# Two attention layers, a low-rank feed-forward and a routed feed-forward in one kernel: the loop written out, and turned scores and bias moved to TensorE

## What was changed

The program is written out: no loop, and each engine has its own list of calls, in which work of different pairs is interleaved (pairs 0 and 1 first, then 2 and 3). In layer 0 the bias and mask are put into PSUM by TensorE ahead of the score products, from a bf16 table with three parts of the bias and the mask. The scores are then worked plain (for the maximum) and turned (for the exponential) in both layers, with stacks of two times 64 rows. Parts of queries and keys are subtracted in PSUM by TensorE. The feed-forward's second product goes through its rank of 32. The combine weights go to HBM and come back spread by transfers, GpSimd multiplies by them, for the last pair with VectorE beside it and in two halves. Inputs are packed into fewer transfers, issued in an order written by hand from SyncE, ScalarE and GpSimd.

```diff
...
@@ setup and rings @@
-rel_d = nc.dram_tensor("rel_bias_scratch", (HEADS, REL + 1), F32, kind="Internal").ap()
+comb_d = nc.dram_tensor("combine_scratch", (2, EXPERTS * TOK), F32, kind="Internal").ap()
+rel_d = nc.dram_tensor("rel_bias_scratch", (3, HEADS, REL + 1), BF16, kind="Internal").ap()
...
+DOWN_ORDER = (UNITS, 0, 1, 2, 3)
+BESIDE = (1, 3)
...
@@ SyncE @@
+    def store_windows():
+        freed(sp, "rel")
+        sp.dma_start(rel_d.rearrange("n h j -> h n j"), relp).then_inc(sem("rel_stored"), 16)
+    def load_windows():
+        sp.wait_ge(sem("rel_stored"), 16)
+        for n in range(3):
+            src = bass.AP(tensor=rel_d.tensor, offset=n * HEADS * (REL + 1),
+                          ap=[[1, 32], [REL + 1, HEADS], [1, WIN]])
+            sp.dma_start(wins[32 * n:32 * n + 32], src).then_inc(sem("wins_in"), 16)
...
+    def max_rows(l, p, b):
+        freed(sp, f"n{l}{p}{b}")
+        freed(sp, f"S{l}{p}{b}1")
+        w = p % 2
+        sp.dma_start(stacks[f"Q{l}{w}"][MAX_ROW::8, :, b * SEQ:(b + 1) * SEQ], nmT[:, l, w, b])\
+          .then_inc(sem(f"max{l}{w}{b}_in"), 16)
+    def store_weights(p):
+        freed(sp, f"ct{p}")
+        sp.dma_start(comb_d[p % 2].rearrange("(e t) -> e t", e=EXPERTS), combT[:, p % 2]).then_inc(sem("comb_stored"), 16)
+    def spread_weights(p):
+        w = p % 2
+        sp.wait_ge(sem("comb_stored"), 16 * (p + 1))
+        if p >= 2:
+            sp.wait_ge(sem("weighted"), UNITS * (p - 1))
+        if p < PAIRS - 1:
+            for k in range(2):
+                spread(w, k, 0, ECH).then_inc(sem(f"spread{w}_in"), 16)
+        else:
+            for n in range(2):
+                for k in range(2):
+                    spread(w, k, n * UNITS, UNITS).then_inc(sem(f"spread_last{n}_in"), 16)
+    def spread(w, k, c, chunks):
+        src = bass.AP(tensor=comb_d.tensor, offset=((w * 2 + k) * ECH + c) * TOK, ap=[[0, 64], [1, chunks * TOK]])
+        return sp.dma_start(cbS[64 * k:64 * k + 64, w, c:c + chunks].rearrange("s c t -> s (c t)"), src)
...
+    load_ctx(0, 1)
+    load(rel_in, rel_in_d, "rel")
+    fixed_rows(0, 0)
+    load_ctx(1, 4)
+    load_x(1, 4)
+    stack("K", 0, 0, 0)
+    store_windows()
+    stack("K", 1, 0, 0)
+    stack("K", 2, 0, 0)
+    load_windows()
+    load(second[:], second_d, "second")
+    stack("Q", 1, 0, 0)
+    stack("Q", 2, 0, 0)
+    stack("Q", 0, 0, 0)
+    fixed_rows(1, 0)
+    stack("K", 1, 1, 0)
+    load(rowb[:], rows_d.partition_broadcast(128), "rows")
+    stack("Q", 0, 0, 1)
...
@@ GpSimd @@
-    def less_least(b, i):
-
-        for c in range(4):
-            h = slice(4 * c, 4 * c + 4)
-            after(pool, f"mx0{b}", i, c + 1, 4)
-            pool.tensor_tensor(es[:, b, h], es[:, b, h], mx[:, 0, b, h].unsqueeze(2).broadcast_to([128, 4, SEQ]),
-                               ALU.subtract).then_inc(sem(f"less0{b}"), 1)
-
+    def split_max(l, p, b):
+        w = p % 2
+        freed(pool, f"S{l}{p}{b}1")
+        to = nm[:, l, w, b].rearrange("p (hh d c j) -> p d c hh j", hh=2, d=8, c=2)
+        src, rest = mx[:, l, w, b], mr[:, l, b]
+        pool.tensor_copy(to[:, 0], src).then_inc(sem(f"max_top{l}"), 1)
+        pool.wait_ge(sem(f"max_top{l}"), 2 * p + b + 1)
+        pool.tensor_tensor(rest, src, to[:, 0], ALU.subtract).then_inc(sem(f"max_rest{l}"), 1)
+        pool.wait_ge(sem(f"max_rest{l}"), 2 * p + b + 1)
+        pool.tensor_copy(to[:, 1], rest).then_inc(sem(f"max_mid{l}"), 1)
+        pool.wait_ge(sem(f"max_mid{l}"), 2 * p + b + 1)
+        pool.tensor_tensor(to[:, 2], rest, to[:, 1], ALU.subtract).then_inc(sem(f"max_split{l}"), 1)
+    def weigh(p, u):
+        if p == PAIRS - 1:
+            pool.wait_ge(sem(f"spread_last{u // 2}_in"), 32)
+        elif u == 0:
+            pool.wait_ge(sem(f"spread{p % 2}_in"), 32 * (p // 2 + 1))
+        freed(pool, f"g{p}{u}")
+        h = at(f"h{p}{u}")
+        pool.tensor_tensor(h[:].rearrange("p (c t) -> p c t", c=2), h[:].rearrange("p (c t) -> p c t", c=2),
+                           cbS[:, p % 2, 2 * u:2 * u + 2], ALU.mult).then_inc(sem("weighted"), 1)
...
@@ ScalarE @@
-        act.activation(es[:, b, h], es[:, b, h], ACT.Exp, scale=-1.0).then_inc(sem(f"p0{b}"), 1)
-        free(act.activation(pt[:, 0, b, 4 * c:4 * c + 4, :], src[:], ACT.Copy), "t", f"T0{b}{c}", i)
+    def weights(l, p, b, c):
+        use = f"T{l}{p}{b}{c}"
+        src = read(act, use)
...
+        free(act.activation(at(f"p{l}{p}{b}{c}")[:].rearrange("p a j q -> p a (j q)"), src[:], ACT.Exp), use)
...
@@ VectorE @@
-    def row_max0(b, i):
-
-        def least(c):
-            freed(dve, "s", f"S0{b}{c}", i)
-            dve.tensor_reduce(mx[:, 0, b, 4 * c:4 * c + 4], es[:, b, 4 * c:4 * c + 4], AX.X, ALU.min)\
-               .then_inc(sem(f"mx0{b}"), 1)
-
-        for c in range(4):
-            src = read(dve, "s", f"S0{b}{c}", i)
-            free(dve.tensor_tensor(es[:, b, 4 * c:4 * c + 4], src[:].rearrange("p (h k) -> p h k", h=4),
-                                   biasq[:, 2 * c:2 * c + 2].rearrange("p a b k -> p (a b) k"), ALU.add),
-                 "s", f"S0{b}{c}", i)
-            if c:
-                least(c - 1)
-        least(3)
-
-    def row_max1(b, p, turn):
+    def row_max(l, p, b, c):
+        use = f"S{l}{p}{b}{c}"
+        src = read(dve, use)
+        free(dve.tensor_reduce(mx[:, l, p % 2, b, c].rearrange("p a j -> p (a j)"),
+                               src[:].rearrange("p a (j k) -> p (a j) k", j=4), AX.X, ALU.max), use)
+    def weigh(p, u):
+        dve.wait_ge(sem(f"spread_last{u // 2}_in"), 32)
+        freed(dve, f"g{p}{u}")
+        h = at(f"h{p}{u}")
+        dve.tensor_tensor(h[:].rearrange("p (c t) -> p c t", c=2), h[:].rearrange("p (c t) -> p c t", c=2),
+                          cbS[:, p % 2, 2 * u:2 * u + 2], ALU.mult).then_inc(sem("weighted_beside"), 1)
...
@@ TensorE @@
-    def turn_weights0(b, cs, i):
-
-        for c in cs:
-            after(pe, f"p0{b}", i, c + 1, 4)
-            dst = fill(pe, "t", f"T0{b}{c}", i)
-            for s in range(4):
-                ins = pe.transpose(dst[:, s * SEQ:(s + 1) * SEQ], es[:, b, 4 * c + s], ident[:])
-            filled(ins, "t", f"T0{b}{c}", i)
-
-    def spread(c, turn):
-
-        dst = fill(pe, "t", f"cb{c}", turn)
-        filled(pe.matmul(dst[:, 0:TOK], expsel[:, c], combT[:], start=True, stop=True), "t", f"cb{c}", turn)
+    def less_part(t, n, l, p):
+        pe.wait_ge(sem(f"{t}{('top', 'mid')[n]}{l}"), p + 1)
+        if n == 0 and l == 0 and p == 0:
+            pe.wait_ge(sem("first_in"), 16)
+        pe.matmul(at(f"{t}{l}{p}")[:, 0:TOK], negib, parts(t, l, p)[:, n], start=False, stop=True,
+                  skip_group_check=True).then_inc(sem(f"{t}{('less', 'rest')[n]}{l}"), 1)
+    def score_bias(t, p, b, c):
+        if p == 0 and b == 0:
+            if c == 0:
+                pe.wait_ge(sem(f"mask_{t}_in"), 16)
+            copies_ready(pe, t, c)
+        dst = fill(pe, f"{t}0{p}{b}{c}")
+        for hh in range(2):
+            h = HALF * hh + 4 * c
+            for g in range(4):
+                pe.matmul(dst[32 * g:32 * g + 32, hh], stack4, bias[t][:, g, h:h + 4],
+                          start=True, stop=False, skip_group_check=True)
+    def products(dst, left, right, l, b, c):
+        tok = slice(b * SEQ, (b + 1) * SEQ)
+        for j in range(4):
+            for hh in range(2):
+                r = slice(64 * hh, 64 * hh + 64)
+                ins = pe.matmul(dst[:, hh, j * SEQ:(j + 1) * SEQ], left[r, 4 * c + j, tok], right[r, 4 * c + j, tok],
+                                start=(l == 1), stop=True, skip_group_check=True)
+        return ins
+    def scores(l, p, b, c):
+        w = p % 2
+        q, k = stacks[f"Q{l}{w}"], stacks[f"K{l}{w}"]
+        use = f"S{l}{p}{b}{c}"
+        if b == 0 and c == 0:
+            pe.wait_ge(sem(f"stack_K{l}{w}_in"), stack_count("K", l, p))
+            pe.wait_ge(sem(f"stack_Q{l}{w}_in"), stack_count("Q", l, p))
+        dst = at(use) if l == 0 else fill(pe, use)
+        filled(products(dst, q, k, l, b, c), use)
+    def turned(l, p, b, c):
+        w = p % 2
+        use = f"T{l}{p}{b}{c}"
+        dst = at(use) if l == 0 else fill(pe, use)
+        if c == 0:
+            pe.wait_ge(sem(f"max{l}{w}{b}_in"), 16 * (p // 2 + 1))
+        filled(products(dst, stacks[f"K{l}{w}"], stacks[f"Q{l}{w}"], l, b, c), use)
+    def context(l, p, b, c):
+        use = f"C{l}{p}{b}"
+        if l == 0 and b == 0 and c == 0:
+            freed(pe, f"v{p}")
+        freed(pe, f"T{l}{p}{b}{c}")
+        dst = fill(pe, use) if c == 0 else at(use)
+        pt = at(f"p{l}{p}{b}{c}")
+        for hh in range(2):
+            for j in range(4):
+                out = dst[32 * j:32 * j + 32, 0:TOK].rearrange("p (qb a i) -> p qb a i", a=2, i=32)[:, :, hh]
+                ins = pe.matmul(out, va[:, p % 2, b, l, 4 * hh + j, 16 * c:16 * c + 32], pt[:, hh, j],
+                                start=(c == 0 and hh == 0), stop=(c == 1), skip_group_check=True)
```

(279 more changed lines are left out.)

2055 lines of the change are left out of this document (1085 added, 970 removed), and 25 rows, old and new, of the table SLOTS.

## The program it belongs to

```python
def attention(x, ctx, Wq, bq, Wk, bk, Wv, bv, Wo, bo, bias=None, mask=None):   # 16 heads of 8
    Q, K, V = heads(x, Wq, bq), heads(ctx, Wk, bk), heads(ctx, Wv, bv)
    energy = einsum('bhqd,bhkd->bhqk', Q, K) / sqrt(8)
    if bias is not None:
        energy = where(mask, finfo.min, energy + bias)       # rpe_table[bucket(k - q)] of each head
    return merge(einsum('bhqk,bhkd->bhqd', softmax(energy), V)) @ Wo + bo

def moe(x):
    scores = sigmoid(l2norm(x) @ l2norm(gate_w).T)           # 16 experts
    combine = top 8 of scores, divided by their sum, else 0
    g, u = x @ w_gate[e], x @ w_up[e]                        # 16 experts x 64 hidden
    routed = sum_e combine[e] * ((silu(g) * u) @ w_down[e])
    return routed + (silu(x @ sw_gate) * (x @ sw_up)) @ sw_down

x = x + attention(layernorm(x), ctx, ..., bias, mask)        # layer 0
x = x + (gelu(layernorm(x) @ U1 @ V1 + b1) @ U2) @ V2 + b2
x = x + attention(layernorm(x), ctx, ...)                    # layer 1
x = x + moe(layernorm(x))
```

## Where the time went without the edit

| what | value |
|---|---|
| median of 3 runs | 290.1 us (289.87 to 290.55) |
| profiled execution | 289.99 us, span 288.2 us, 4710 instructions |
| mean granted TensorE clock | 0.858 |
| busy TensorE matmul / weight load | 206.6 us (72%) / 152.5 us (53%) |
| busy VectorE / ScalarE / GpSimd | 173.8 / 128.0 / 82.8 us |
| GpSimd takes the extreme away (L412) | 33.3 us, 32 of 1053 ns |
| VectorE adds the bias (L720) | 21.2 us, 32 of 684 ns |
| ScalarE exponential, then copy of the turned weights, layer 0 (L538, L543) | 19.0 + 18.3 us |
| TensorE spreads combine weights (L1114) | 8.4 us, 32 |
| TensorE, second product of the feed-forward (L1083) | 8.1 us, 64 |

### One profiled run, no edit

The page is one execution under the profiler, slowest core; times in us unless marked ns, Lnnn a source line. Parts: engine busy times, 40 slices in busy tenths (PEclk is TensorE's granted clock), DMA queues, the critical chain, the costliest instruction groups (busy, mean ns, idle before and its releaser), DMA issues. The chain is left out here.

```text
span 288.2 us, 4710 instructions
## 1 busy us (share of the span) xinstructions
PE 206.6 (72%) x1541; PEld 152.5 (53%) x1541; DVE 173.8 (60%) x509; ACT 128.0 (44%) x272; POOL 82.8 (29%) x110
## 2 busy tenths in 40 slices
PE   2812779545878777967878688597886978682996
PEld 1511556334557556645667466365674855261783
DVE  4646884238885855488867644767566254815642
ACT  2510565425676491335783923363736422341420
POOL 1402672437155321132453313231511021001000
PEclk9965597795899999968999999956898979786699
DMA  4562811203001210120013201100010002000000
GB/s 121 153 174 71 272 41 41 70 24 93 3 4 41 72 50 4 48 64 0 3 32 77 50 5 27 46 1 6 16 42 0 0 2 55 20 4 0 1 0 18
DMA packets 21895, 12.61 MB, mean 44 GB/s; under 512 B 2966, under 2 KB 20998, under 8 KB 21878
## 3 DMA queue, kind: packets, MB, share of 16 engines
q1 hardware_dynamic: 20790, 11.88, 15.6%
q10 hardware_dynamic: 1088, 0.52, 0.7%
HBM read 5.44 MB, written 0.54 MB: 21 GB/s over the span
## 5 line engine op out<-in xcount | busy, mean ns | idle before, releaser
L412 POOL TENSOR_TENSOR es<-es,mx 128x512 f32<-128x512 f32 x32 | 33.3, 1053 | 37.4 <-DVE mx L715 36.8
L846 DVE TENSOR_TENSOR hT<-gb,bank 128x256 f32<-128x256 f32 x32 | 13.4, 421 | 31.8 <-PE bank L1114 14.5
L1030 PE MATMUL bank<-ident,es 128*128 128x128 f32 x128 | 25.1, 344 | 10.2 <-ACT es L538 10.0
L538 ACT ACTIVATE es<-es 128x512 f32<-128x512 f32 x32 | 19.0, 625 | 27.4 <-POOL es L412 27.3
L371 POOL TENSOR_TENSOR rstd<-ve,half 128x2 f32<-128x2 f32 x16 | 11.2, 698 | 69.6 <-DVE ve L702 69.3
L582 ACT ACTIVATE gth<-bank 128x256 f32<-128x256 f32 (+1 forms) x36 | 13.2, 382 | 32.8 <-PE bank L1100 32.7
L1055 PE MATMUL bank<-pt,va 128*32 128x128 f32 x512 | 26.3, 301 | 0.0
L1030 PEld LDWEIGHTS bank<-ident,es 128*128 128x128 f32 x128 | 18.8, 177 | 14.1 <-ACT es L538 13.8
L1100 PE MATMUL bank<-xnT,wg 128*128 128x256 f32 (+1 forms) x72 | 25.9, 445 | 0.0
L720 DVE TENSOR_TENSOR es<-bank,biasq 128x512 f32<-128x512 f32 x32 | 21.2, 684 | 7.5 <-PE bank L1014 7.4
L543 ACT ACTIVATE pt<-bank 128x512 f32<-128x512 f32 x32 | 18.3, 593 | 11.1 <-PE bank L1030 10.9
(11 more groups left out here) (131 smaller groups left out, 384.2 us busy)
## 6 DMA issues: line engine op xcount, KB each, us to landing
kst<-ksp SPq DMA_DIRECT2D x24, 64.0 KB, 2.6
qst<-qsp SPq DMA_DIRECT2D x48, 32.0 KB
kst<-ksp SPq DMA_DIRECT2D x48, 32.0 KB
qst<-qsp SPq DMA_DIRECT2D x24, 64.0 KB, 2.6
biasq<-rel_bias_scratch SPq DMA_DIRECT2D x2, 512.0 KB, 4.7
wg<-in_wg SPq DMA_DIRECT2D x1, 544.0 KB, 4.0
wu<-in_wu SPq DMA_DIRECT2D x1, 544.0 KB, 5.9
wd<-in_wd SPq DMA_DIRECT2D x1, 512.0 KB, 5.9
```

Source lines behind the costliest of these rows:

```text
L412: pool.tensor_tensor(es[:, b, h], es[:, b, h], mx[:, 0, b, h].unsqueeze(2).broadcast_to([128, 4, SEQ]), ALU.subtract).then_inc(sem(f"less0 ...
L538: act.activation(es[:, b, h], es[:, b, h], ACT.Exp, scale=-1.0).then_inc(sem(f"p0{b}"), 1)
L1030: ins = pe.transpose(dst[:, s * SEQ:(s + 1) * SEQ], es[:, b, 4 * c + s], ident[:])
```

## Expected

TensorE was taken to bound the kernel, its work falling from 206.6 to 188 us. A 28 us start with 12 of that work, about 180 us for the remaining 176, and 10 us of end holes gave 218 us, range 200 to 240.

## On the chip

Faster: a run takes 32.9% less time than it did.

The changed kernel takes 194.41 us, median of 10 runs (193.09 to 197.92), against 289.98 us before; the ratio is 0.6711, 95% interval 0.6685 to 0.6736. The profiled execution took 193.82 us with a span of 192.0 us.

A forecast was written before the change was run, and what follows sets the result against it.

The forecast's parts named there:

- The forecast of TensorE's work: TensorE's matmuls, whole kernel: 206.6 us less removed and old score work, plus new scores, bias and subtractions, gives 188 us.
- Work that stays: TensorE matmuls the change leaves alone: kept at old cost within the 206.6 us, only changed terms subtracted or added.
- The narrower feed-forward: TensorE's feed-forward products: narrowing them saves perhaps 5 us.
- Score products: TensorE's scores: the old 40.8 us become 512 products of 64 rows by 128 columns, taken as 36 us.
- the range of 28 to 56 us: Score products: 56 us at the old 109 ns each, 28 if the two row halves overlap fully.
- Bias products: TensorE's added bias: 256 matmuls of 512 columns in four column groups, 15 to 30 us, taken as 20.
- Subtractions of parts: Subtractions of parts on TensorE: add 5 us of work.
- The sum of the holes: TensorE's idle time: start of 28 us with 12 of work, 176 us of work in about 180, end holes some 10.
- The start: Setup, with a chain of transfers, two through HBM, for the bias windows: 28 us with 12 of TensorE work.
- The hole that was forecast for the last pair's router, trip through HBM and weighing: Kernel's end: these lie open, only partly covered by gate products, leaving holes of some 10 us.
- TensorE stays first: Busy time by engine: VectorE, GpSimd and ScalarE get lighter and stay under 145 us each, so TensorE still bounds.
- The strongest way to be slower: Column and row groups do not overlap: bias 110 us, scores 56, TensorE busy about 298, kernel about 325; slower overall 0.03.

The follow-up runs named there:

- the run with both operands in SBUF: Changed kernel with 32 extra 128x512 passes each on VectorE, ScalarE and GpSimd, behind the releasing instructions and spread over both layers: 223.25 us.

## Afterwards

### Why the direction was right and the time came out below the range

**The main cause.** TensorE, which bounds both kernels, is kept fed. Its idle time fell from 81.6 to 25.8 us, 56 of the 96 us of span, and its busy time from 206.6 to 166.2. What the parts are worth was read by putting them back into the changed kernel. Passes on VectorE, GpSimd and ScalarE as long as those that the change took away cost 49 us (243.8 us), the 128 turns on TensorE cost 12.5 (206.9 us), and both cost 60 (254.5 us). The other 34 us stay. They hold the new order, some 10 us of other TensorE work, 29 us less of VectorE's and the new loads, and no run parts them.

The short chains are worth far more in the new order. In the old one, taking out 54 us of passes (row minimum and GpSimd's subtraction) brought only 9.4 us (279.7 us); there TensorE still waited 20.2 us on layernorms, as before. In the new one, 33 us of passes on GpSimd alone cost 26.6. How much of the gain comes only where order and short chains meet is not known, since the run in the old order kept VectorE's bias addition, ScalarE's copy and the turns. The loop itself brought nothing: written out, the old kernel took 289.5 us. That a poor order spoils the same matmuls was seen outright: sorted by turns they took 369.5 us.

**The forecast of TensorE's work, 188 us, was the step that failed.** It measured 166.2, and those 22 us are nearly the 24 by which the time was missed. Three of its terms were mis-sized, one was right:

- Work that stays was carried over at its old price, 127 us; it measured 109 (166.2 less 26.2 for scores, 21.2 for bias and 9.8 for subtractions). Gate and up products went from 42.2 us to 29.8 + 2.6, value products from 26.3 to 20.4, down products from 23.4 to 17.4 + 2.8. The narrower feed-forward, put at 5 us less, went from 8.1 to 2.6 + 2.7, 2.8 less.
- Score products were put at 36 us and took 26.2, which is below the 28 that the forecast gave as the end of full overlap. Its price of 109 ns each was a mean over both clock levels: at full clock an old product held TensorE 68 ns, and a new one holds it 41. So the two row halves overlap in part, and the range of 28 to 56 us started from too high a price.
- Bias products were put at 20 us and took 21.2.
- Subtractions of parts, for which the forecast gave no rows, were put at 5 us and took 9.8.

**Why work that stays got cheaper.** The trace of before holds matmuls at both clock levels, 1.2 and 2.4 GHz. Cut into pieces of one microsecond, 51.5 of its 206.6 busy us lay where the granted clock was near 0.50, and in the changed kernel 15.9 of 166.2. A burst of 32 value products took 2.79 us at the low level and 1.54 at the full one. So with up to half of such time given back, the clock is worth up to 18 of the 40 us by which busy time fell, an estimate. Most of it is not in the work that stays: 31 of the 51.5 us were turns and old score products, and 12 of the 15.9 are new scores, bias and subtractions. For the work that stays, 21 us at the low level became 4, which gives back up to 8 of its 18 us.

The rest is not the clock. The down products had only 0.2 of their 23.4 us at the low level and still went to 20.2: they stood in bursts of four, most of them, and now stand in bursts of 8 to 32. The value products go round four column strips instead of two, and at full clock hold TensorE 34 to 37 ns each instead of 46. That longer bursts are what makes the others cheaper is argued from such rows; no run tried it alone.

The clock column does not show all of the low level. In the first microseconds of both kernels it reads 1.00, yet in the changed kernel the two products of one key matrix took 1.22 us at 7.2 us and 0.67 at 18.7. Counted by such durations, about 7 busy us more of before and 12 of the changed kernel were slow, so the 18 us above are rather 16.

The turn-sorted run shows the other direction with the very same matmuls: 119.9 of its 224.6 busy us lay at the low level. The longest stretch at the low level in the kernel before lies in its start, between 15 and 36 us (mean granted clock 0.53), where TensorE had long holes, one of 8.2 us behind VectorE; the changed kernel from 30 to 60 us, nearly without a hole, shows 0.99. The Trainium skill, page "TensorE: Matmul & The Clock Gate", section "What's actually happening", says that the default state is throttled and that activity releases it; the traces agree, with 0.936 for the dense order and 0.729 for the thin one.

**The sum of the holes came out, by luck in part.** The start was put at 28 us with 12 of work, and the later holes at 4 us between and 10 at the end, 30 us in all. Measured: 30 us of start with 19.0 of work, and 14.7 us of holes after that, 25.8 in all. But the later holes lie elsewhere: 9.6 us from 30 to 150 us and 5.1 from there on. The hole that was forecast for the last pair's router, trip through HBM and weighing did not come. TensorE waited 0.2 us on a weighed or gated result there, and worked on gate and down products of the last two pairs; 2.7 us follow its last product. In the start TensorE had keys and queries of other pairs to work on while the bias windows travelled through HBM; it still waited 4.8 us for the first copied window.

**TensorE stays first: right.** VectorE measured 123.2 us, ScalarE 107.7 and GpSimd 71.0, all under the 145 that the forecast allowed. Turns worth 15.7 us put back on TensorE lengthened the kernel by 12.5. But the forecast treated the other engines as harmless once they were under TensorE's time. They are not: 33 us of passes on GpSimd alone, which was busy 37% of the time, cost 26.6 us (221.1 us), since they stood between scores and turned scores. TensorE then waited 18.9 us on the row maxima instead of 1.2, and its own matmuls took 179.1 us instead of 166.2.

**The strongest way to be slower did not come.** It had row halves and column groups run one after another, 56 us for the scores and 110 for the bias. They took 26.2 + 21.2: at full clock eight bias products of 512 columns hold TensorE 0.44 us, 55 ns each, while 256-column products held it 216 ns each before, a mean over both clock levels. The Trainium skill, same page, section "Measured speedup vs the span model", gives 2.38 times for three column tiles of 512 columns; no row here has a lone 512-column bf16 product to set beside ours.

**What stays open.** How the 34 us that stay divide between the interleaving of two pairs, the reordered first transfers, VectorE's lighter work and the new form of the scores was not tried, nor was the last pair's split of the combine weights undone. The old order was not run with all of the relief.

### What to carry to other kernels

Price the work that stays, and not only the work that changes: read how much of the bounding engine's busy time lies at the low clock, and expect part of it back if the holes close (51.5 of 206.6 us here, so up to 26, an estimate). Take the price of one product from bursts at one clock level, and not from a mean over both (68 against 109 ns for a score product here). Give each engine's queue work of another pair at each place where a chain would lie open, and then shorten the chains too: here the new order with long chains and the turns took 254.5 us, the old order with part of the relief 279.7, both changes together 194.4. An engine that is idle 60% of the time is not free if its work stands between two products of the engine that bounds the kernel.

### What the runs showed of the hardware

The same 1851 matmuls took 166.2 us of busy time in one order and 224.6 in another, at mean granted clocks of 0.936 and 0.729, and 128 float32 turns of 128x128 took 25.1 us (196 ns each) in the old kernel, 14.0 of them at the low clock level, and 15.7 us (122 ns each) in the new, none of them there.

Additions of 128x512 on VectorE with both operands in SBUF took up to 2.2 times as long while GpSimd was at work. They averaged 689 ns with one operand in PSUM (679 to 692), and 927 ns with both in SBUF (median 682, longest 1507), while GpSimd's passes averaged 1136 ns instead of 1042. Rows of the run with both operands in SBUF (start and length in us):

```profile
86.10 1.41 DVE L960 TENSOR_TENSOR pad<-wqk 128x512 bf16<-128x512 f32 x1
85.92 3.60 POOL L487 TENSOR_TENSOR cbS<-wqk 128x512 bf16<-128x512 f32 x3
...
160.78 0.68 DVE L960 TENSOR_TENSOR pad<-wqk 128x512 bf16<-128x512 f32 x1
```

All nine additions of 1.40 us or more began while a GpSimd pass ran, and the eight behind the last of these passes took 0.68 or 0.69 us each. The Trainium skill, page "GPSIMD Engine Reference", section "Specifications", names the SBUF interfaces as shared with VectorE, with contention for instructions with two SBUF inputs; these rows agree with it.
